# Attention block: the second image's statistics behind two maxima, later images normalised as x*scale+shift

**Profiler page.** The page is one execution under the profiler, slowest core; times in us unless marked ns, Lnnn a source line. Parts: engine busy times, 40 slices in busy tenths (PEclk is TensorE's granted clock), DMA queues, the critical chain, the costliest instruction groups (busy, mean ns, idle before and its releaser), DMA issues.

```text
span 243.9 us, 3571 instructions; the slowest of 8 cores (242.4 to 243.9 us)
## 1 busy us (share of the span) xinstructions
PE 234.4 (96%) x1152; PEld 197.7 (81%) x1152; DVE 177.9 (73%) x252; ACT 131.6 (54%) x174; POOL 11.3 (5%) x13
## 2 busy tenths in 40 slices
PE   7888999988999999999999999999999999999995
PEld 7866888776888888888888888888888888888785
DVE  1579788899888875979788875979556955678331
ACT  2052568986757536585557536585565556654100
POOL 0000005800000000000000000000000000000000
PEclk9999999999999999999999999999999999999999
DMA  5930007577564319862675319352684368448741
GB/s 115 283 118 1 3 10 163 95 211 213 98 164 59 113 16 234 210 153 80 120 184 106 112 20 233 94 97 78 124 217 67 112 122 214 69 123 186 194 172 44
DMA packets 16929, 30.63 MB, mean 126 GB/s; under 512 B 1680, under 2 KB 3984, under 8 KB 16912
## 3 DMA queue, kind: packets, MB, share of 16 engines
q1 hardware_dynamic: 16768, 30.41, 51.7%
q10 hardware_dynamic: 144, 0.00, 0.0%
HBM read 9.44 MB, written 4.19 MB: 56 GB/s over the span
## 4 chain that ended last, share of the span: by engine, by line
PE 70%; DVE 9%; issue 8%; ACT 6%; DMA 4%; SPq 1%; DVEq 0%; POOL 0%; ACTq 0%; POOLq 0%
PE ps_out L599 10%; PE ps_out L600 10%; PE ps_out L601 10%; PE ps_scores L599 10%; PE ps_scores L601 9%; PE ps_scores L600 9%; PE ps_task L601 4%; PE ps_task L600 4%; PE ps_task L599 4%; DMA x_sb<-x 3%; DVE neg_max L490 2%; ACT probs L392 2%; DMA moved<-flipped 2%; DVE bn L441 1%; ACT pT_hi L361 1%
## 5 line engine op out<-in xcount | busy, mean ns | idle before, releaser
L392 ACT ACTIVATE probs<-ps_scores,neg_max 128x1024 f32<-128x1024 f32 x32 | 35.7, 1115 | 46.3 <-DVE neg_max L490 46.2
L490 DVE TENSOR_REDUCE neg_max<-ps_scores 128x1 f32<-128x1024 f32 x32 | 39.1, 1221 | 26.9 <-PE ps_scores L601 26.7
L599 PE MATMUL ps_scores<-h_hi,mix_hi 128*128 128x512 f32 x128 | 50.3, 393 | 2.4 <-DVE mix_lo L479 1.8
L399 ACT ACTIVATE probs<-probs,row_inv 128x1024 f32<-128x1024 f32 x32 | 36.9, 1154 | 28.0 <-DVE row_inv L495 27.8
L600 PE MATMUL ps_scores<-h_lo,mix_hi 128*128 128x512 f32 x128 | 49.9, 390 | 0.0
L601 PE MATMUL ps_scores<-h_hi,mix_lo 128*128 128x512 f32 x128 | 49.9, 390 | 0.0
L599 PE MATMUL ps_out<-pT_hi,val_hi 128*128 128x512 f32 (+1 forms) x112 | 43.0, 384 | 0.4 <-DVE pT_lo L485 0.4
L600 PE MATMUL ps_out<-pT_lo,val_hi 128*128 128x512 f32 (+1 forms) x112 | 42.9, 383 | 0.0
L601 PE MATMUL ps_out<-pT_hi,val_lo 128*128 128x512 f32 (+1 forms) x112 | 42.8, 382 | 0.0
L485 DVE TENSOR_TENSOR pT_lo<-moved,pT_hi 128x1024 fp32r<-128x1024 f32 x32 | 38.3, 1199 | 3.0 <-ACT pT_hi L361 3.0
L511 DVE STREAM_TRANSPOSE flipped<-probs 128x1024 f32<-128x1024 f32 x32 | 39.5, 1234 | 0.8 <-ACT probs L399 0.8
(11 more groups left out here) (63 smaller groups left out, 264.5 us busy)
## 6 DMA issues: line engine op xcount, KB each, us to landing
moved<-flipped SPq DMA_DIRECT2D x60, 256.0 KB, 4.7
y<-x SPq DMA_DIRECT2D x8, 512.0 KB, 7.3
out<-y SPq DMA_DIRECT2D x7, 512.0 KB, 5.4
x_sb<-x SPq DMA_DIRECT2D x2, 1024.0 KB, 7.0
x_sb<-x SPq DMA_DIRECT2D x4, 256.0 KB, 5.4
y<-x SPq DMA_DIRECT2D x1, 1024.0 KB, 10.8
moved<-flipped SPq DMA_DIRECT2D x8, 128.0 KB, 3.1
flipped<-qkv_w SPq DMA_DIRECT2D x1, 512.0 KB, 8.0
```

What stands on the lines that cost most here:

```text
L392: nc.scalar.activation(probs[:, s].rearrange("p (d j a) -> p d j a", d=QUARTERS, a=Q), by_quarter, ACT.Exp, bias=neg_max[:, s:s + 1], accu ...
L399: nc.scalar.mul(probs[:, s], probs[:, s], row_inv[:, s:s + 1]).then_inc(scaled, 1)
L490: nc.vector.tensor_reduce(neg_max[:, g % 2:g % 2 + 1], ps_scores[:, g % 2], AX_X, ALU.max, negate=True).then_inc(max_ready, 1)
L599: nc.tensor.matmul(dst, w_hi, m_hi, start=start, stop=False)
```

**Old kernel.**

| what | us |
|---|---|
| time, median of 3 runs (259.07 to 270.48) | 259.91 |
| span of the profiled execution, slowest core | 243.9 |
| spans of the 8 cores | 242.4 to 243.9 |
| PE busy | 234.4 (96%) |
| DVE busy | 177.9 (73%) |
| ACT busy | 131.6 (54%) |
| POOL busy | 11.3 (5%) |

**Computes.**

```python
def group_norm(x, w, b):
    B, C, H, W = x.shape
    xg = x.reshape(B, GROUPS, C // GROUPS, H, W)
    mu = xg.mean(axis=(2, 3, 4), keepdims=True)
    var = xg.var(axis=(2, 3, 4), keepdims=True)
    xn = ((xg - mu) * jax.lax.rsqrt(var + EPS)).reshape(B, C, H, W)
    return xn * w[None, :, None, None] + b[None, :, None, None]
B, C, H, W = x.shape            # 32, 256, 32, 32, float32
N = H * W
h = group_norm(x, norm_w, norm_b)
qkv = jnp.einsum('oc,bchw->bohw', qkv_w, h)
q, k, v = jnp.split(qkv, 3, axis=1)
q = q.reshape(B, C, N).transpose(0, 2, 1)
k = k.reshape(B, C, N)
v = v.reshape(B, C, N).transpose(0, 2, 1)
attn = jax.nn.softmax(jnp.einsum('bnc,bcm->bnm', q, k) * C ** (-0.5), axis=-1)
out = jnp.einsum('bnm,bmc->bnc', attn, v).transpose(0, 2, 1).reshape(B, C, H, W)
return x + jnp.einsum('oc,bchw->bohw', proj_w, out) + proj_b[None, :, None, None]
```

**Patch.** The statistics of the second image leave the stretch ahead of the first step and stand in steps 0 and 1, each behind that step's maximum; its group statistics move from step 0 to step 1, its scaling from step 2 to step 3, and its two high halves from steps 2 and 3 to steps 3 and 4. Images after the first are written as `x * gain + shift` with `shift = gain_b - mu * gain` (two small VectorE operations more for each image), in place of `(x - mu) * gain` with the bias added later. The high half is then a plain copy, and the low half a plain subtraction: one GpSimd operation for each tile in place of two for the second image, a `tensor_tensor` in place of a `scalar_tensor_tensor` on VectorE for the others.

```diff
+        def stats_step(b, t):
+            return t
+
         def norm_step(b):
-            return MEAN_STEP if b else 0
+            return MEAN_STEP if b else MEAN_STEP - 1
...
             def norm_high(c, t):
-                act.wait_ge(centred, CT * c + t + 1)
-                nc.scalar.activation(h_hi[:, c % 2, t], x_of(c)[:, t], ACT.Identity,
-                                     bias=gain_b[:, t:t + 1]).then_inc(h_hi_ready, 1)
+                act.wait_ge(normed, CT * (c - 1) + t + 1)
+                nc.scalar.copy(h_hi[:, c % 2, t], x_of(c)[:, t]).then_inc(h_hi_ready, 1)
...
-            def norm_low(c, t, cols=slice(0, N)):
-                here = x_of(c)[:, t, cols]
-                bias = gain_b[:, t:t + 1].broadcast_to(list(here.shape))
+            def norm_low(c, t):
                 pool.wait_ge(h_hi_ready, CT * c + t + 1)
-                nc.gpsimd.tensor_tensor(here, here, bias, ALU.add).then_inc(biased, 1)
-                pool.wait_ge(biased, CT * POOL_NORMS.index(c) + t + 1)
-                nc.gpsimd.tensor_tensor(h_lo[:, c % 2, t, cols], here, h_hi[:, c % 2, t, cols].bitcast(F32),
+                nc.gpsimd.tensor_tensor(h_lo[:, c % 2, t], x_of(c)[:, t], h_hi[:, c % 2, t].bitcast(F32),
                                         ALU.subtract).then_inc(h_ready, 1)
...
+            def group_shift(c):
+                dve.wait_ge(gain_ready, c + 1)
+                nc.vector.tensor_tensor(mu_gain[:], mu[:, 0:CT], gain[:], ALU.mult).then_inc(mu_gain_ready, 1)
+                dve.wait_ge(mu_gain_ready, c)
+                nc.vector.tensor_tensor(shift[:], gain_b, mu_gain[:], ALU.subtract).then_inc(shift_ready, 1)
+
+            def scale(c, t):
+                dve.wait_ge(shift_ready, c)
+                nc.vector.tensor_scalar(x_of(c)[:, t], x_of(c)[:, t], gain[:, t:t + 1], shift[:, t:t + 1],
+                                        ALU.mult, ALU.add).then_inc(normed, 1)
+
+            def norm_low(c, t):
+                dve.wait_ge(h_hi_ready, CT * c + t + 1)
+                nc.vector.tensor_tensor(h_lo[:, c % 2, t], x_of(c)[:, t], h_hi[:, c % 2, t].bitcast(F32),
+                                        ALU.subtract).then_inc(h_ready, 1)
...
             for task in PROLOGUE:
                 task_low(task)
-            for t in range(CT):
-                channel_stats(1, t)
             dve.wait_ge(fold_hi, 2)
...
                 if b + 1 < B:
-                    if b > 0 and 0 <= i - norm_step(b) + 2 < CT:
-                        channel_stats(b + 1, i - norm_step(b) + 2)
+                    for t in range(CT):
+                        if i == stats_step(b, t):
+                            channel_stats(b + 1, t)
                     if i == norm_step(b) + 2:
                         group_scale(b + 1)
+                        group_shift(b + 1)
                         for t in range(CT):
-                            centre(b + 1, t)
+                            scale(b + 1, t)
```

More of the change, by code:

```diff
@@ L121, in attention_block @@
         gain = sb("gain", [P, CT])
+        mu_gain = sb("mu_gain", [P, CT])
+        shift = sb("shift", [P, CT])
         neg_max = sb("neg_max", [P, 2])
@@ L162, in attention_block @@
         gain_ready = sem("gain_ready")
+        mu_gain_ready = sem("mu_gain_ready")
+        shift_ready = sem("shift_ready")
+        normed = sem("normed")
         table_loaded = sem("table_loaded")
@@ L165, in attention_block @@
         h_hi_ready = sem("h_hi_ready")
-        biased = sem("biased")
         h_ready = sem("h_ready")
@@ L429, in _ @@
                     for t in range(CT):
-                        norm_low(c, t, slice(0, N) if c else slice(BANK, N))
+                        norm_low(c, t)
         @block.vector
@@ L463, in group_scale, with centre @@
                 nc.vector.tensor_tensor(gain[:], back[:, 1, 0:CT], gain_w, ALU.mult).then_inc(gain_ready, 1)
-            def centre(c, t, cols=slice(0, N), ready=centred):
-                dve.wait_ge(mu_ready, c + 1)
-                dve.wait_ge(gain_ready, c + 1)
[L468 to L475, removed]
+            def centre(t, cols, ready):
+                dve.wait_ge(mu_ready, 1)
+                dve.wait_ge(gain_ready, 1)
+                nc.vector.tensor_scalar(x_sb[:, t, cols], x_sb[:, t, cols], mu[:, t:t + 1],
+                                        gain[:, t:t + 1], ALU.subtract, ALU.mult).then_inc(ready, 1)
@@ new lines, in first_low @@
+            def first_low(t, cols, high, ready):
+                dve.wait_ge(high, t + 1)
+                nc.vector.scalar_tensor_tensor(h_lo[:, 0, t, cols], x_sb[:, t, cols], gain_b[:, t:t + 1],
+                                               h_hi[:, 0, t, cols].bitcast(F32), ALU.add,
+                                               ALU.subtract).then_inc(ready, 1)
+            def group_shift(c):
+                dve.wait_ge(gain_ready, c + 1)
+                nc.vector.tensor_tensor(mu_gain[:], mu[:, 0:CT], gain[:], ALU.mult).then_inc(mu_gain_ready, 1)
+                dve.wait_ge(mu_gain_ready, c)
+                nc.vector.tensor_tensor(shift[:], gain_b, mu_gain[:], ALU.subtract).then_inc(shift_ready, 1)
@@ L540, in _ @@
             for t in range(CT):
-                centre(0, t, slice(0, BANK), first_centred)
+                centre(t, slice(0, BANK), first_centred)
             dve.wait_ge(fold_hi, 1)
@@ L545, in _ @@
             for t in range(CT):
-                norm_low(0, t, slice(0, BANK), first_hi_ready, first_ready)
+                first_low(t, slice(0, BANK), first_hi_ready, first_ready)
             for t in range(CT):
-                centre(0, t, slice(BANK, N), centred)
-            if 0 not in POOL_NORMS:
-                for t in range(CT):
-                    norm_low(0, t, slice(BANK, N))
+                centre(t, slice(BANK, N), centred)
+            for t in range(CT):
+                first_low(t, slice(BANK, N), h_hi_ready, h_ready)
             for task in PROLOGUE:
                 task_low(task)
-            for t in range(CT):
-                channel_stats(1, t)
             dve.wait_ge(fold_hi, 2)
```

**After the run.**

| | before | after |
|---|---|---|
| time, us, median of 4 (range) | 259.75 (259.07 to 270.48) | 263.44 (263.21 to 265.45) |
| span of the profiled execution, us | 243.9 | 261.8 |
| mean granted clock in it | 1.000 | 0.912 |

What follows compares the result with a forecast made beforehand. The prediction took TensorE's waits before 58 us as what counts: 2.2 to 2.9 us late at the next image's product, about 0.8 regained, so 1.3 to 1.9 us later overall; 261.3 us, range 259.2 to 263.3.

Steps and rivals of the forecast that it cites:

- Later images offer nothing, only TensorE's waits before 58 us count.: From about 57.7 us TensorE has no wait that matters; removing all its earlier waits would give some 2 us.
- The earlier first maximum is worth little.: First maximum, with statistics now behind it, starts about 1.1 us sooner; TensorE itself waits there only some 0.2 us.
- The second high half starts at 48.5 to 49.7 us.: Second image's second h_hi, behind step 4's pT_hi and a delayed fourth exponential, starts then instead of at 43.41 us.
- The subtraction takes 2.4 us, h_lo is ready at 51 to 52.2 us, TensorE waits 2.7 us.: Second image's low half on GpSimd: only a subtraction, saving 2.1 us; TensorE waits about 2.7 us instead of 0.7.
- The wait for mix_lo behind it is absorbed.: TensorE's following wait of 0.76 us on mix_lo goes, because TensorE arrives there later.
- the exponential held up by the scaling: Fourth exponential, delayed by scaling now in front of its maximum; second h_hi comes behind it; no separate size given.
- Enters the saturated part 1.3 to 1.9 us later. Nothing behind gives it back.: TensorE, 2.2 to 2.9 us late at the next image's product, regains about 0.8; the remaining delay lasts to the end.
- Over 2% slower through a collision of the image load with the moves.: Later h_lo delays the third image's 1 MB load, which collides with transposed blocks' moves; 4 us slip, 266 us; chance 0.04.

**Why the prediction was wrong.**

The main cause: the change puts the second image's second high half one step later, behind another block's high half on ScalarE. Its low half is ready at about 53 us in place of 49, TensorE waits 3.6 to 3.9 us for it in place of 0.7 to 1.1, the granted clock falls to half near the end of that wait, and TensorE then works for some 3 to 6 us at half clock. Where the full clock was granted nearly throughout, the change cost a ratio of 1.0186, about 4.6 us of 245. With only that high half put back a step the ratio to the kernel before was 1.0046 (1.0018 to 1.0075): about 3.4 of the 4.6 us are gone. With the high half left in its late place, but TensorE kept busy in the wait with matmuls on zeros, it took 247.38 and 248.14 us, against 249.54 to 250.23 us without them: about 2 us of the 4.6 are the clock, the other 2.6 or so the waits.

The forecast was a loss of 1.4 us, 261.3 us with a range to 263.3. The median was 263.44 us, close above that range, but the loss of about 4.6 us is three times the one forecast.

Point by point:

- **Later images offer nothing, only TensorE's waits before 58 us count.** Right for the waits: in the trace after none of TensorE's is listed behind 63.02 us, where the stretch without waits begins. The new formulas at the old steps measured a ratio of 1.0049, no gain, but a wait of 2.9 us before 58 us and half clock behind it are in that number.
- **The earlier first maximum is worth little.** Right: it started at 22.77 us in place of 24.05. The exponential of step 3 still started at 37.73 us in place of 39.21, that of step 4, behind the scaling, at 44.79 in place of 44.47: the lead was used up in between.
- **The second high half starts at 48.5 to 49.7 us.** Right to 0.2 us: 48.34, directly behind the block's high half in step 4, as the program order has it.
- **The subtraction takes 2.4 us, h_lo is ready at 51 to 52.2 us, TensorE waits 2.7 us.** Too small. It took 3.33 us, ended at 52.87, and the wait was 3.57 us. The size was taken from a row of the kernel before, in which GpSimd's subtraction began beside VectorE's maximum and transposition. In the new place it began beside VectorE's low half of a transposed block, a subtraction with both inputs in SBUF. Over the traces the duration goes with the time for which that operation ran beside the start of GpSimd's: 2.41 us with none, 2.85 with 0.60 us, 3.05 with 0.79, 3.33 with 1.10. Beside its end only, for 0.22 and 0.35 us, it lengthened nothing: 2.39 and 2.35 us. The Trainium skill, "GPSIMD Engine Reference", section 1 "Specifications", says that GpSimd shares its SBUF interfaces with VectorE, with contention when VectorE's instruction has two SBUF inputs. The rows with an overlap at the start agree, 0.9 us for an overlap of 1.1, those at the end don't show it; no run took that overlap away by itself.
- **The wait for mix_lo behind it is absorbed.** Right: the wait of 0.76 us is gone, and one of 0.26 us stands six matmuls later. But the exponential held up by the scaling, which the forecast named, was left out of its sum: TensorE's wait for it went from 0.46 to 1.28 us. ScalarE had waited 2.34 us for a reciprocal that stands behind the scaling in VectorE's program.
- **"Enters the saturated part 1.3 to 1.9 us later. Nothing behind gives it back."** This is the step that failed. It was the sum of 2.2 to 2.9 us late at the next image's product, less about 0.8 got back; from the forecast's own times for h_lo, 51 to 52.2 against 49.34, it should have been 1.7 to 2.9, less 0.8. Measured, the product began 3.54 us later (53.02 against 49.48) and 0.9 us came back, so the waits alone came to about 2.6 us. Added to the 259.9 us before, they give 262.5 us, still inside the forecast's range. And a whole term was missing: the clock. With 3.57 us without work the granted clock stood at 0.50 from 52 to 58 us, and matmuls of 512 columns started 0.43 us apart in place of 0.23. The Trainium skill, "TensorE: Matmul & The Clock Gate", section "What's actually happening", names these two states, 1.2 GHz when idle and 2.4 GHz when busy; the trace agrees, and the kernel with the filled wait prices the lower one at about 2 us. The waits of 0.7 and 0.8 us in this stretch of the kernel before had left the clock at 1.00, so no row of it showed the price.
- **Over 2% slower through a collision of the image load with the moves.** It didn't happen in the changed kernel. A collision of that kind can be read in the kernel with the new formulas at the old steps, where the load went out at 48.15 us, ScalarE waited 1.17 us for transposed blocks, and TensorE 2.88 us for mix_lo in place of 1.36. It would explain why a shorter GpSimd chain didn't pay; that link is argued, not isolated.

**What to carry to other kernels.**

An operation that is made shorter and moved a step later in one edit has two prices: here the move alone lost about 7.0 us and the shorter form gave some 2.4 back. Price the new place by the program order of the engine that feeds it, not by the duration saved. When a change lengthens a wait of a TensorE that is otherwise full, add the half clock behind the wait to the sum. Waits of 0.7 to 1.4 us left the clock at 1.00 here. One of 3.6 to 3.9 us cost itself and about 2 us more. Between them it varied: with the high half put back all eight cores waited 2.2 us and five of them fell to half clock.

**What was not expected of the hardware.**

- The same kernel before took 259.75 us in the first comparison and 245.16 us in another, with a span of 243 to 244 us at a granted clock of 0.999 or more on all eight cores in both profiles taken of it. A profile at full clock doesn't show at which clock the timed runs went. Yet the ratio of after to before was the same in both, 1.0176 and 1.0186.
- A lower level in the first profile of the kernel after is 0.81, mixed with 1.00 from 44 us to the end (mean 0.91 to 0.93). The Trainium skill, "TensorE: Matmul & The Clock Gate", section "Seeing it yourself", tells of a current limiter that takes a whole die to 13/16 of the clock once three of its cores run dense matmuls. The value agrees, the rule doesn't: the kernel before ran on eight cores at 0.999 to 1.000, with TensorE 96% busy on the slowest of them, and where 0.81 appeared in the fill with real operands it held pairs of cores (0 and 1, 4 and 5 at 0.887 to 0.888 mean, the other four at 0.999 or more).
- That fill, 12 matmuls of 512 columns, came with a lowered clock on at least four cores in all 4 runs and cost them 20 us of span; in the traced run 0.81 lasted on those cores from about 51 to beyond 200 us. With zeros in its place it came in 1 of 4 and 4 of 6 runs, and with no fill at all in 3 of 27 runs of the kernel before and 1 of 4 of the kernel after. So the operands alone don't decide it, whether the fill does is not shown for zeros, and why it comes stays open.
